# A pre-norm Mamba block with a routed FFN: skip term as a diagonal matmul, silu and gate on VectorE, 12 of 16 C pairs on GpSimd

**Profile.** The page is one execution under the profiler, slowest core; times in us unless marked ns, Lnnn a source line. Parts: engine busy times, 40 slices in busy tenths (PEclk is TensorE's granted clock), DMA queues, the critical chain, the costliest instruction groups (busy, mean ns, idle before and its releaser), DMA issues.

```text
span 2144.1 us, 28538 instructions
## 1 busy us (share of the span) xinstructions
PE 1694.9 (79%) x7648; PEld 945.6 (44%) x7648; DVE 1861.0 (87%) x2256; ACT 1423.5 (66%) x2756; POOL 1886.6 (88%) x892
## 2 busy tenths in 40 slices
PE   2444669798887979888797988889798888977898
PEld 1112225454544545454444544445354444544574
DVE  1899989899998989999998999989899999989810
ACT  3565667677686767768676776867677676766532
POOL 1999999899998999999998989989899998989701
PEclk8676779999998999999998999999999999989999
DMA  5535453543545444444545354354535535453100
GB/s 176 142 87 123 111 136 92 132 116 100 127 98 149 100 115 116 110 120 98 148 103 134 90 130 117 84 148 103 143 81 132 127 86 121 102 151 87 33 8 13
DMA packets 145762, 235.19 MB, mean 110 GB/s; under 512 B 21040, under 2 KB 45872, under 8 KB 145072
## 3 DMA queue, kind: packets, MB, share of 16 engines
q1 hardware_dynamic: 145584, 233.18, 43.2%
HBM read 190.11 MB, written 42.99 MB: 109 GB/s over the span
## 4 chain that ended last, share of the span: by engine, by line
PE 31%; POOL 27%; issue 18%; DVE 8%; DMA 7%; SPq 4%; ACT 3%; POOLq 0%; DVEq 0%; ACTq 0%
POOL hs L1050 13%; POOL hs L1062 7%; PE bank L586 6%; PE bank L632 5%; PE y_ps L651 5%; PE bank L637 4%; PE bank L619 4%; PE bank L600 4%; DMA b_rep<-bc_scratch 4%; DVE decay L964 3%; DVE hs L954 3%; SPq L446 2%; DMA rep_scratch<-z_dt 2%; POOL e_dt L1040 2%; POOL z_gate L1003 2%
## 5 line engine op out<-in xcount | busy, mean ns | idle before, releaser
L1050 POOL TENSOR_TENSOR hs<-dx_rep,b_rep 128x2048 f32<-128x2048 f32 x256 | 1163.6, 4546 | 106.8 <-DMA dx_rep<-rep_scratch 83.0
L964 DVE TENSOR_TENSOR_SCAN decay<-decay,state,hs 128x512 f32<-128x512 f32 x704 | 880.6, 1275 | 103.4 <-POOL hs L1050 89.0
L785 ACT ACTIVATE decay<-dt_rep,a_sb 128x512 f32<-128x512 f32 x1024 | 677.3, 684 | 31.9 <-DMA dx_rep<-rep_scratch 14.7
L651 PE MATMUL y_ps<-hs,nsum 128*32 128x512 f32 x2048 | 298.3, 658 | 212.9 <-POOL hs L1062 102.7
L954 DVE TENSOR_TENSOR hs<-decay,c_rep 128x1024 f32<-128x1024 f32 x352 | 422.9, 1201 | 0.0
L964 DVE TENSOR_TENSOR_SCAN hs<-decay,state,hs 128x512 f32<-128x512 f32 x320 | 405.9, 1268 | 1.3 <-ACT decay L785 0.7
L1062 POOL TENSOR_TENSOR hs<-hs,c_rep 128x1024 f32<-128x1024 f32 x160 | 379.4, 2371 | 5.4 <-ACT state L799 3.7
L632 PE MATMUL bank<-ident,r 128*128 128x128 f32 x1920 | 291.8, 314 | 67.8 <-ACT r L763 28.6
L632 PEld LDWEIGHTS bank<-ident,r 128*128 128x128 f32 x1920 | 267.5, 223 | 134.5 <-ACT r L763 33.0
L619 PE MATMUL bank<-w_i_sb,x_t 128*128 128x512 f32 x512 | 257.8, 627 | 50.0 <-ACT e_dt L706 15.9
L799 ACT COPY state<-decay 128x2 f32<-128x2 f32 x352 | 56.6, 161 | 334.1 <-DVE hs L954 326.7
(11 more groups left out here) (99 smaller groups left out, 1730.2 us busy)
## 6 DMA issues: line engine op xcount, KB each, us to landing
dt_rep<-rep_scratch SPq DMA_DIRECT2D x256, 256.0 KB, 4.4
dx_rep<-rep_scratch SPq DMA_DIRECT2D x256, 256.0 KB, 7.2
b_rep<-bc_scratch SPq DMA_DIRECT2D x256, 64.0 KB, 2.8
rep_scratch<-e_dt SPq DMA_DIRECT2D x32, 512.0 KB, 2.8
rep_scratch<-z_dt SPq DMA_DIRECT2D x32, 512.0 KB, 3.7
c_rep<-bc_scratch SPq DMA_DIRECT2D x256, 64.0 KB, 2.1
xin<-in_u SPq DMA_DIRECT2D x16, 512.0 KB, 3.9
xr<-in_u SPq DMA_DIRECT2D x16, 512.0 KB, 4.2
```

Of the source, the lines that this page charges most:

```text
L651: mm = pe.matmul(y_ps[32 * j:32 * j + 32, :], nsum[:], hs[s % 4][:, j, :], start=k == 0, stop=k == KG - 1)
L785: nc.scalar.activation(decay[:, j, :], dt_rep[m % 2][:, j, :], ACT.Exp, scale=a_sb[:, J * s + j:J * s + j + 1]).then_inc(decay_ready, 1)
L964: v.tensor_tensor_scan(hs[s % 4][:, j, :] if kept else decay[:, j, :], decay[:, j, :], hs[s % 4][:, j, :], state[:, b, n:n + 1], ALU.mult, ...
L1050: nc.gpsimd.tensor_tensor(hs[s % 4][:], dx_rep[m % 2][:], b_rep[:, k, :].unsqueeze(1).to_broadcast([P, J, T]), ALU.mult).then_inc(input_re ...
```

**Starting point.**

| | before |
|---|---|
| time, median of 3 runs | 2143.67 us (2138.79 to 2143.72) |
| the profiled execution's own time | 2145.87 us |
| its span | 2144.1 us |
| PE busy | 1694.9 us, 79% |
| DVE busy | 1861.0 us, 87% |
| ACT busy | 1423.5 us, 66% |
| POOL busy | 1886.6 us, 88% |
| chain that ended last, by engine | PE 31%, POOL 27%, issue 18%, DVE 8%, DMA 7%, SPq 4%, ACT 3% |

**Task.**

```python
u_inner = u @ W_in.T + b_in                 # u: 4 x 2048 x 256, after a layer norm
x, z = jnp.split(u_inner, 2, axis=-1)       # 512 channels each
dbc = x @ W_x.T + b_x                       # delta_raw (16), B (16 states), C (16 states)
delta = softplus(delta_raw @ W_dt.T + b_dt)
# per time step t, channel d and state n:
h = h * exp(delta * A) + x * delta * B
y = einsum('bdn,bn->bd', h, C)              # the sum over the 16 states
y = y + x * D                               # the skip term
y = y * (z * sigmoid(z))                    # silu and gate
x1 = u + y @ W_out.T + b_out
out = x1 + ffn(layernorm(x1))               # Wi 256 -> 1024, two of four experts, Wo back
```

**Patch.**

- The skip term `x * D`: before, one VectorE operation that adds it to `y_ps` on the way to `gated`. After, a matmul with `diag(D)` starts the sum in `y_ps`, and the state sums are added to it.
- The gate: before, ScalarE wrote `z` and `exp(-z)`, VectorE clamped and added 1 in PSUM, ScalarE took `exp(-ln())`, and GpSimd made two products. After, ScalarE writes `relu(z + 41)`, then `exp(41 - .)`, `ln(. + 1)`, `exp(-.)` in SBUF in one buffer `e_gate`; VectorE makes `silu = (z + bias) * e_gate` from the PSUM bank (`S main`) and `gated = y_ps * silu` (`Y`).
- C pairs of tiles 2 and 3: GpSimd has them in steps with `s % 4 < 3` (12 of 16), before in steps with `s % 3 != 0` (10 of 16).
- The tables of side jobs are new on every engine; the hardware loop holds chunks 3 to 10 in two turns, before chunks 2 to 13 in three.

```diff
-BIG = 1e18
+BOUND = 41.0
 ...
 DVE_SIDE = [
-    "N0 pre | N1 pre |  | ",
+    "N0 pre, N1 pre |  |  | ",
+    " |  | Y3 post | ",
     " |  |  | ",
-    "Y3 post |  |  | ",
-    " |  |  | K0 late",
-    " | F0 post, W0 main, F1 post |  | ",
-    "F2 post, F3 post | P0 post | P1 post | Y0 main",
+    " |  | K0 late | ",
+    "F0 post | F1 post | F2 post | F3 post, S0 main",
+    "P0 post |  | P1 post | Y0 main",
     " |  |  | ",
-    "W1 main |  |  | ",
-    " | C0 pre |  | K1 late",
     " |  |  | ",
-    "W2 main, Y1 main |  |  | ",
-    "H0 post | H1 post, H2 post |  | H3 post, H4 post",
-    "H5 post | K2 late, H6 post, W3 main, H7 post | H8 post | H9 post, M0 post",
-    "M1 post | Y2 main |  | ",
+    "S1 main, C0 pre |  |  | K1 late",
+    " |  | Y1 main | ",
+    " |  | H0 post | ",
+    " | H1 post | H2 post, S2 main, H3 post | H4 post",
+    "H5 post | H6 post, K2 late, H7 post | H8 post | H9 post",
+    "M0 post | M1 post | Y2 main | S3 main",
 ...
 POOL_SIDE = [
-    "A1 pre",
-    "O1 pre, R1 late, R2 late",
-    "S3 post, G2 post, G3 post",
-    "V1 main, R3 late",
-    "U1 main",
+    "A1 pre, R1 late",
+    "O1 pre, R2 late",
+    "V1 main",
+    "U1 main, R3 late",
+    "",
     "A2 post",
-    "S0 main",
-    "O2 post, G0 main, R4 late",
-    "",
-    "S1 main, R5 late",
-    "G1 main, S2 main",
-    "V0 pre",
-    "U0 pre, R6 late",
+    "O2 post",
+    "R4 late",
+    "",
+    "R5 late",
+    "",
+    "V0 pre, U0 pre, R6 late",
+    "",
     "W0 post, R7 late",
 ...
-POOL_STEPS = [s for s in range(STEPS) if s % 3]
+POOL_STEPS = [s for s in range(STEPS) if s % KG < 3]
 ...
-LOOP_FROM, LOOP_TO = 2, NC - 2
+LOOP_FROM, LOOP_TO = 3, 3 + 2 * BATCH
 ...
-            def sum_states(c, s):
+            def sum_states(c, s, odd):
 
                 m, k = divmod(s, KG)
+                if k == 0:
+                    at_least(pe, gated_ready, M * c + m)
+                    pe.matmul(y_ps[:], skip[:, m, :], x_t[odd][:, m, :], start=True, stop=False, skip_group_check=True)
                 if s in POOL_STEPS:
                     pe.wait_ge(prod_vector, vector_products(c, s, 0))
                     pe.wait_ge(prod_pool, pool_products(c, s))
                 else:
                     pe.wait_ge(prod_vector, vector_products(c, s, 1))
-                if k == 0:
-                    at_least(pe, y_read, M * c + m)
                 for j in range(J):
-                    mm = pe.matmul(y_ps[32 * j:32 * j + 32, :], nsum[:], hs[s % 4][:, j, :], start=k == 0,
-                                   stop=k == KG - 1)
+                    mm = pe.matmul(y_ps[32 * j:32 * j + 32, :], nsum[:], hs[s % 4][:, j, :], start=False,
+                                   stop=k == KG - 1, skip_group_check=True)
 ...
                 elif letter == "E":
 
-                    at_least(act, gated_ready, M * q + i - 1)
+                    if i == 0:
+                        act.wait_ge(bound_ready, 1)
+                    if i == 0:
+                        at_least(act, gated_ready, M * q)
+                    else:
+                        wait_read(act, c, when, "E", (i - 1,))
                     ps, _ = wait_filled(act, job[:2], c, when)
-                    nc.scalar.activation(z_gate[i % 2][:], ps[:], ACT.Identity, bias=b_in_sb[:, M + i:M + i + 1])
-                    nc.scalar.activation(ps[:], ps[:], ACT.Exp, scale=-1.0, bias=nb_z[:, i:i + 1]).then_inc(exp_z, 1)
+                    nc.scalar.activation(e_gate[:], ps[:], ACT.Relu, bias=high_z[:, i:i + 1]).then_inc(bound_z, 1)
+                elif letter == "V":
+                    act.wait_ge(bound_z, M * q + i + 1)
+                    nc.scalar.activation(e_gate[:], e_gate[:], ACT.Exp, scale=-1.0, bias=bound[:, 0:1]).then_inc(exp_z, 1)
+                elif letter == "W":
+                    act.wait_ge(exp_z, M * q + i + 1)
+                    nc.scalar.activation(e_gate[:], e_gate[:], ACT.Ln, bias=1.0).then_inc(log_z, 1)
                 elif letter == "Z":
-                    act.wait_ge(clamp_z, M * q + i + 1)
-                    at_least(act, silu_ready, M * q + i)
-                    b = BANK[f"E{i}"]
-                    nc.scalar.activation(e_gate[:], banks[b][:], ACT.Ln).then_inc(freed[b], 1)
-                    wait_read(act, c, when, "E", [i])
+                    act.wait_ge(log_z, M * q + i + 1)
                     nc.scalar.activation(e_gate[:], e_gate[:], ACT.Exp, scale=-1.0).then_inc(sig_ready, 1)
 ...
-                elif letter == "W":
-                    dve.wait_ge(exp_z, M * q + i + 1)
+                elif letter == "S":
+                    dve.wait_ge(sig_ready, M * q + i + 1)
+                    at_least(dve, gated_ready, M * q + i)
                     b = BANK[f"E{i}"]
-                    v.tensor_scalar(banks[b][:], banks[b][:], BIG, 1.0, ALU.min, ALU.add).then_inc(clamp_z, 1)
+                    v.scalar_tensor_tensor(out=silu[:], in0=banks[b][:], scalar=b_in_sb[:, M + i:M + i + 1], in1=e_gate[:],
+                                           op0=ALU.add, op1=ALU.mult).then_inc(freed[b], 1)
                 elif letter == "Y":
+                    wait_read(dve, c, when, "E", (i,))
                     dve.wait_ge(nsum_done, STEPS * q + KG * (i + 1))
-                    v.scalar_tensor_tensor(out=gated[odd][:, i, :], in0=x_t[odd][:, i, :], scalar=d_sb[:, i:i + 1],
-                                           in1=y_ps[:], op0=ALU.mult, op1=ALU.add).then_inc(y_read, 1)
+                    v.tensor_tensor(gated[odd][:, i, :], y_ps[:], silu[:], ALU.mult).then_inc(gated_ready, 1)
 ...
-                elif letter == "S":
-                    pool.wait_ge(sig_ready, M * q + i + 1)
-                    g.tensor_tensor(z_gate[i % 2][:], z_gate[i % 2][:], e_gate[:], ALU.mult).then_inc(silu_ready, 1)
-                elif letter == "G":
-                    pool.wait_ge(y_read, M * q + i + 1)
-                    pool.wait_ge(silu_ready, M * q + i + 1)
-                    g.tensor_tensor(gated[odd][:, i, :], gated[odd][:, i, :], z_gate[i % 2][:], ALU.mult).then_inc(gated_ready, 1)
```

More of the change, by code:

```diff
@@ L191, in assign_banks @@
                 at = place("dve", name)
+            elif letter == "E":
+                at = place("dve", "S" + name[1])
             elif letter == "H":
@@ L194, in assign_banks @@
             else:
-                at = place("act", {"J": "S", "E": "Z"}.get(letter, letter) + name[1])
+                at = place("act", {"J": "S"}.get(letter, letter) + name[1])
             free[bank[name]] = at - UNITS * PHASE[x.split()[1]]
@@ L265, in block_program @@
         b_in_sb = sb("b_in_sb", [P, 2 * M])
-        nb_z = sb("nb_z", [P, M])
+        high_z = sb("high_z", [P, M])
+        bound = sb("bound", [P, 1])
         b_x_sb = sb("b_x_sb", [P, 1])
@@ L281, in block_program @@
         e_dt = sb("e_dt", [P, 2, T])
-        z_gate = [sb(f"z_gate{i}", [P, T]) for i in range(2)]
+        skip = sb("skip", [P, M, P])
+        silu = sb("silu", [P, T])
         e_gate = sb("e_gate", [P, T])
@@ L344, in block_program @@
         c_loaded = [sem(f"c_loaded{k}") for k in range(KG)]
[L345 to L348, removed]
+        (decay_ready, input_ready, scan_done, state_kept, prod_vector, prod_pool, nsum_done, gated_ready,
+         bound_z, exp_z, log_z, sig_ready) = (sem(n) for n in (
+            "decay_ready", "input_ready", "scan_done", "state_kept", "prod_vector", "prod_pool", "nsum_done",
+            "gated_ready", "bound_z", "exp_z", "log_z", "sig_ready"))
         (xr_loaded, ln2_part, ln2_root, ln2_newton, x2_ready, router, router_exp, r1_ready,
@@ L353, in block_program @@
         sp_turn, dve_turn, last_sums = sem("sp_turn"), sem("dve_turn"), sem("last_sums")
+        skip_ready, bound_ready = sem("skip_ready"), sem("bound_ready")
         mask_step, second_step, weight_step = sem("mask_step"), sem("second_step"), sem("weight_step")
@@ L401, in sweep @@
         def sweep(eng, body):
-            for c in (-1, 0, 1):
+            for c in range(-1, LOOP_FROM):
                 body(c, c % BATCH, parts_of(c))
-            with eng.Fori(0, (NC - 4) // BATCH) as turn:
+            with eng.Fori(0, (LOOP_TO - LOOP_FROM) // BATCH) as turn:
                 for off in range(BATCH):
-                    body(turn * BATCH + (2 + off), (2 + off) % BATCH, parts_of(2))
-            for c in (NC - 2, NC - 1, NC, NC + 1):
+                    body(turn * BATCH + (LOOP_FROM + off), (LOOP_FROM + off) % BATCH, parts_of(LOOP_FROM))
+            for c in range(LOOP_TO, NC + 2):
                 body(c, c % BATCH, parts_of(c))
@@ L419, in block_program @@
         raw_b_out = hs[3][:, 0, 0:D]
-        first_loads = ((w_in_sb[:], w_in), (ident[:], ident_in), (b_in_sb[:], b_in), (nb_z[:], b_in[:, M:2 * M]),
+        first_loads = ((w_in_sb[:], w_in), (ident[:], ident_in), (b_in_sb[:], b_in), (high_z[:], b_in[:, M:2 * M]),
                        (w_x_sb[:], w_x), (b_x_sb[:], b_x), (hs[1][:, 0, :], w_dt), (b_dt_sb[:], b_dt),
@@ L484, in store_out @@
```

(22 more changed lines are left out.)

**Estimate beforehand.** GpSimd and VectorE together bound the long middle; afterwards VectorE is longest, making the stretch 2.5% shorter, 50 us over roughly 2000 us of scans. With start, tail and order giving nothing, 2144 - 50 = 2094, rounded to 2095 us, range 2052 to 2135.

**Outcome.** Run time went down by 3.2%.

The kernel after takes 2073.45 us (median; 2073.21 to 2074.57), the kernel before 2143.69 us in the same comparison: a ratio of 0.9676, 95% interval 0.9658 to 0.9694, 70 us less.

A forecast was written before the change was run, and what follows sets the result against it.

The forecast's parts named there:

- work per engine: Whole kernel: GpSimd was to lose 88 us of busy time and VectorE 35 us, while TensorE gained 80 us.
- Both engines bound it, and the longest one counts: Long middle, 900 to 1414 us: GpSimd 93.7% and VectorE 93.2% busy; time falls only as far as the longer does.
- The mis-sized term: Stretch of 514 us: VectorE, then longest with 470 us, again busy for 93.7%, giving 501 us, 2.5% less.
- the forecast's 2000 us: Roughly the time in which scans run, over which the stretch's saving was to give 50 us.
- The new order of side jobs I count as neutral.: Side-job tables on every engine: the new order was counted as neutral, with no term in the sum.
- 80 us to TensorE: 64 added skip matmuls of 512 columns, two records of 0.627 us each: 80 us in all, 5 us per chunk.
- strongest rival: TensorE gives hs buffers back late; half its 80 us reaches the path: about 2184 us; chance of slower overall 0.09.

**Why the prediction was right, and where a term was off.**

**The outcome and its main cause.** The forecast was 2095 us, 2052 to 2135, faster; measured were 2073.45 us against 2143.69, ratio 0.9676. The main cause is that GpSimd lost the two gate products. With nothing but these made thin (4 of 512 columns) the kernel before fell to 2096.89 us, 47 of the 70 us, and in the trace VectorE's wait for the scan's input, 42.4 us between 400 and 1600 us before, fell to 17.5 us; after the full change it is 0.6 us. The runs also make a path from one kernel to the other, each beside the kernel before: the new tables alone 1.0173 of its time, with twelve C pairs (products with C for two of a step's four tiles) on GpSimd in place of ten 1.0167, with thin gate products as well 0.9900, and the full change 0.9676. On this path the products bring 59 us, and the last step, the new gate chain with its skip matmul and the new bounds of the hardware loop, about 49 us, which pays for the 37 us that the tables cost. So the products are the largest part on both ways, and the gate chain, for which the forecast had no gain beyond the work per engine, is close behind. Its three parts were not measured apart.

**Both engines bound it, and the longest one counts.** The forecast had GpSimd and VectorE bound the kernel before together. The thin products bear it out: with GpSimd relieved and VectorE's work kept, the time fell, and VectorE was busy for 95.6% of 400 to 1600 us. The work per engine was priced right for these two: VectorE's busy time was to fall by 35 us and fell by 35.0; the new silu was priced at 0.738 us and took 0.743; GpSimd was to lose 88 us and lost 80.6. The Trainium skill, GPSIMD Engine Reference, section 4.1, has an elementwise operation with two inputs at about twice the time on GpSimd; by that rule the product is best off GpSimd, and the trace agrees: a gate product took 1.28 us there and 0.685 us on VectorE. The time of one operation doesn't decide alone, though: a C pair took 2.361 us on GpSimd and 1.202 on VectorE, and the kernel after with ten of them on GpSimd in place of twelve took 2160.47 us. VectorE had room for the silu and the gate, 91.4 us, since the skip operation and the clamp left it, also 91.4 us.

**The mis-sized term.** The forecast gave the longest engine after the change the 93.7% that GpSimd had, and so 2.5% less for the stretch (its own 470 us over 0.937 are 502 and not 501 us, 2.4%). VectorE came to 94.8% of 400 to 1600 us. Its own share before was 93.2%, so the scan part shrinks to 0.981 x 0.932 / 0.948 = 0.965 of its length, by 3.5%, and 3.5% of the forecast's 2000 us is the measured 70 us. VectorE's smaller work gives 1.9 of the 3.5 points, the idle time that it no longer has the rest. The forecast had 50 us because it held the waits constant in share, though the cut of GpSimd's load takes away just the wait that VectorE had most of: with thin products alone its share was 95.6%. How much other waits take back depends on the order: it was 94.8% in the kernel after, and 90.6% in the old order with thin products and twelve pairs.

**"The new order of side jobs I count as neutral."** This step was wrong. With the old tables, and the new jobs put into them in one way, the new gate took 2353.71 us; the old gate in the new tables, also in one placement, took 2186.39 us against 2149.21. Nor is the move of two C pairs a term of its own: putting back ten pairs in the kernel after cost 87 us, not the 38 us of VectorE's work, and twelve pairs in the old order, with thin gates, cost 3.2%. With the old gate in the new order they changed nothing (1.0173 and 1.0167). Pairs, places and gate form one fit, and of the 70 us the 23 us beyond the thin products can't be assigned to one of them. That a sum without these terms came within 22 us is in part luck: the 37 us that the tables cost and the 49 us of the gate chain are each more than half of the gain, and mostly cancel.

**TensorE.** The forecast added 80 us to TensorE, as twice the mean length of a record for each of 64 matmuls. The records of one matmul overlap: the 512 records of the FFN input matmuls, 0.627 us each, took 257.8 us together, 1.01 us per matmul, which gives 64 us for 64. The trace has 85.4 us, so the forecast's number was close for a reason that doesn't hold. It let them run beside the rest, and named as its strongest rival that half of them reach the path, by `hs` buffers that come back late. A second, useless copy of each skip matmul added about 40 us, so TensorE isn't free: the rival's mechanism exists, though the gain of the other engines outweighed it. GpSimd's wait for these buffers between 400 and 1600 us went from nothing in the kernel before to 55.7 us, and to 75.9 us with the second copies. But it was 67.9 us with the skip matmuls left out, and 54.9 us in the kernel before with only the tables changed, so the 55.7 us are not the skip matmul's, and the new order is enough to bring them about.

What the first copy costs stays open. Without it the kernel was slower (2094.97 us), with the granted clock from 400 to 1600 us at 0.91 in place of 0.94, and the mean of the FFN output matmuls at 475 ns in place of 442; before the change it was 389 ns at a clock of 0.96. These matmuls stand behind waits of up to 5.4 us for a bank that VectorE's silu gives back, 75.7 us in all, a wait that the kernel before did not have. That the lower clock is why the kernel without the matmul is slower fits these numbers, but no run held the clock and took the matmul away. In the kernel after, TensorE did nothing from 1092 to 1096 us, and its granted clock from 1096 to 1100 us was 0.50, the level of 1.2 GHz. The Trainium skill, TensorE: Matmul & The Clock Gate, section "HAM oscillation — how this bites in real kernels", has the clock fall when TensorE idles between bursts, and this trace agrees. The busy time of a stretch doesn't give the clock by itself: of 20 us, 15.0 busy with one wait of 5.0 us had a clock of 0.83 in the kernel after, 15.4 busy with waits of 1.9 us at most had full clock, 2.4 GHz, in the kernel before.

**What to carry to other kernels.**

Where two engines each have over 90% of a stretch, price a change by the longest engine's work and then look at what that engine was waiting for: if the change relieves the engine that it waits for, its share rises as well, and half of the gain can lie there. With fixed instruction orders on five engines, a split of work such as "12 of 16" has no price of its own; twelve pairs in place of ten saved 87 us in one order, cost 3.2% in another and changed nothing in a third case, so try the split together with the order. A part that looks free on a third engine is better measured by doubling it as well, and with the granted clock beside the time, than by leaving it out alone.

**What the runs showed of the hardware.**

Leaving out 64 matmuls of two 512-column records each lowered TensorE's busy time by 33 us and not by their 85.4 us, and the granted clock in the middle went from 0.94 to 0.91. Doubling them left the clock at 0.94 and added 67 us of busy time. The two records of a matmul overlap: 0.627 us is the mean of one record of 512 columns, and a matmul of two took 1.01 us of TensorE's time. VectorE's four gate operations, old and new, all cost 0.685 to 0.743 us for 512 columns, whether they read PSUM alone (the clamp, 0.691 us) or PSUM and SBUF.
